# A two-layer graph attention kernel: SyncE's transfers, the moved blocks' layout, the bias loads and the order of every engine laid out anew

## The edit

- SP's slot becomes a tuple of stages, as on the other engines. The moves are cut into four stages of four DMAs by target quadrant (`to`). The new order is: quadrants 2 and 3 of `attend`; rows and bias of `norm`; moves to quadrants 1, 3 and 0 of `attend`; quadrants 0 and 1 of `project`; moves to quadrant 2; the store.
- `blocks` and `moved` swap two dimensions, so that a partition's piece in a move is 2 KB in one run where it was two runs of 1 KB.
- Each turn on DVE is done in two halves (256 columns), each after its own exponential.
- `normed` gets a buffer of its own (it lay in `blocks`), and the waits that this needed go away.
- `adj` of a graph is loaded once, into one of four bias buffers, and serves both layers: 32 loads in place of 64.
- The tuples of PE, DVE, ACT and POOL are rewritten. The start of a slot moves too, so that many stages now stand under another name for the same unit.
- `dynamic_dma_scratch_size` is halved.

The diff, cut to its core:

```diff
-        blocks = sb("blocks", [P, TILES, QUADS, MOVED * TILES * HEAD])
-        moved = sb("moved", [P, TILES, QUADS, MOVED * TILES * HEAD])
-        normed = blocks[:, :, :, :].rearrange("p a b c -> p (a b c)")[:, 0:TILES * H].rearrange(
-            "p (i c) -> p i c", i=TILES)
+        blocks = sb("blocks", [P, QUADS, TILES, MOVED * TILES * HEAD])
+        moved = sb("moved", [P, QUADS, TILES, MOVED * TILES * HEAD])
+        normed = sb("normed", [P, TILES, H])
...
-                for to in range(QUADS):
-                    for of in range(QUADS):
-                        sync.dma_start(moved[to * HEAD:(to + 1) * HEAD, :, of, :],
-                                       blocks[of * HEAD:(of + 1) * HEAD, :, to, :]).then_inc(blocks_moved[to], 16)
+                for of in range(QUADS):
+                    sync.dma_start(moved[to * HEAD:(to + 1) * HEAD, of, :, :],
+                                   blocks[of * HEAD:(of + 1) * HEAD, to, :, :]).then_inc(blocks_moved[to], 16)
...
             def slot(attend, project, output, norm):
-                if norm is not None and norm.k > 1:
-                    load_bias(norm)
...
-                if attend is not None:
-                    move_blocks(attend)
...
+                for stage, u, i in (
+                    (stack_quadrant, attend, 2), (stack_quadrant, attend, 3), (load_rows, norm, 0),
+                    (load_bias, norm, 0), (move_blocks, attend, 1), (move_blocks, attend, 3),
+                    (move_blocks, attend, 0), (stack_quadrant, project, 0), (stack_quadrant, project, 1),
+                    (move_blocks, attend, 2), (store, output, 0),
+                ):
...
-                for moves in blocks_moved:
-                    act.wait_ge(moves, u.before(2).count(16 * QUADS, 16 * QUADS))
...
-                dve.wait_ge(rowsT_ready, min(u.count(TILES, 2 * TILES), UNITS * TILES))
                 n = TILES * HEAD
-                to = blocks[:, :, :, step * n:(step + 1) * n].rearrange("p k a (q i) -> p q (k a) i", q=TILES)
...
+                for q in range(TILES):
+                    dve.wait_ge(exp_done, u.count(2 * HEADS, 2 * step + q + 1))
+                    at = step * n + q * HEAD
+                    of = prob[:, step % PROB, q, :].rearrange("p (k a i) -> p a k i", k=TILES, a=QUADS)
+                    turn = nc.vector.transpose(blocks[:, :, :, at:at + HEAD], of)
+                turn.then_inc(blocks_done, 1)
```

More of the change, by code:

```diff
@@ L85, in build @@
         rows = [sb(f"rows{i}", [P, TILES, H]) for i in range(GRAPHS)]
-        bias = [sb(f"bias{i}", [P, TILES, N]) for i in range(3)]
+        bias = [sb(f"bias{i}", [P, TILES, N]) for i in range(GRAPHS)]
         stats = sb("stats", [P, TILES, 6])
@@ L140, in build @@
         rows_loaded = [sem(f"rows_loaded{i}") for i in range(GRAPHS)]
-        bias_loaded = [sem(f"bias_loaded{i}") for i in range(3)]
+        bias_loaded = [sem(f"bias_loaded{i}") for i in range(GRAPHS)]
         blocks_moved = [sem(f"blocks_moved{i}") for i in range(QUADS)]
@@ L210, in load_weights, with load_bias, load_rows @@
                                weights[l, n].rearrange("(c p) o -> p c o", p=P)).then_inc(w_loaded[i % 4], 16)
-            def load_bias(u):
-                sync.wait_ge(neg_done, u.before(3).count(2 * HEADS, 2 * HEADS))
-                sync.dma_start(bias[u.k % 3][:, :, :],
+            def load_bias(u, _=0):
+                if u.t >= GRAPHS:
+                    sync.wait_ge(neg_done, Unit(max(2 * (u.t - GRAPHS) + 2, 3), UNITS).count(2 * HEADS, 2 * HEADS))
+                sync.dma_start(bias[u.t % GRAPHS][:, :, :],
                                adj[u.t].rearrange("(i p) k -> p i k", p=P)
-                               ).then_inc(bias_loaded[u.k % 3], 16)
-            def load_rows(u):
+                               ).then_inc(bias_loaded[u.t % GRAPHS], 16)
+            def load_rows(u, _=0):
                 sync.wait_ge(stored[u.t % GRAPHS], 16 * (u.t // GRAPHS))
@@ L243, in stack_quadrant, with store @@
                                    quad[:, q:k + 1:k - q, :]).then_inc(stacked[g], 16)
+            def store(u, _):
+                sync.wait_ge(result_done, u.count(TILES, TILES))
+                sync.dma_start(out[u.t].rearrange("(i p) c -> p i c", p=P),
+                               rows_of(u)[:, :, :]).then_inc(stored[u.t % GRAPHS], 16)
             first, second = Unit(0, UNITS), Unit(1, UNITS)
@@ L263, in slot @@
             def slot(attend, project, output, norm):
-                if norm is not None and norm.k > 1:
-                    load_bias(norm)
-                    if norm.layer == 0:
-                        load_rows(norm)
-                if attend is not None:
-                    move_blocks(attend)
[L270 to L280, removed]
+                for stage, u, i in (
[4 more added lines that the diff above has]
+                ):
+                    if u is None or stage in (load_bias, load_rows) and (u.layer == 1 or u.k < 2):
+                        continue
+                    if stage == store and u.layer == 0:
+                        continue
+                    stage(u, i)
             program(slot)
@@ L460, in slot @@
                 for stage, u, i in (
[L461 to L467, removed]
-                    (normalise, norm, 1), (rows_high, norm, 0), (copy_probT, attend, 9),
+                    (exps, output, 6), (exps, output, 7), (qk_high, attend, 2), (copy_probT, output, 5),
+                    (exps, output, 8), (exps, output, 9), (copy_probT, output, 6), (copy_probT, output, 7),
+                    (exps, output, 10), (spread_shares, output, 0), (copy_probT, output, 8), (exps, output, 11),
+                    (normalise, project, 0), (normalise, project, 1), (copy_sharesT, output, 0),
+                    (rows_high, project, 0), (copy_probT, output, 9), (rows_high, project, 1), (exps, attend, 0),
+                    (copy_probT, output, 10), (copy_probT, output, 11), (exps, attend, 1), (exps, attend, 2),
+                    (exps, attend, 3), (spread_shares, output, 1), (exps, attend, 4), (qk_high, project, 0),
+                    (copy_sharesT, output, 1), (qk_high, project, 1), (exps, attend, 5), (copy_probT, attend, 4),
                 ):
```

66 lines of the change are left out of this document (31 added, 35 removed).

## The program it belongs to

```python
h = jnp.maximum(_layernorm(x, axis=-1), 0.0)
q, k, v = h @ Wq.T, h @ Wk.T, h @ Wv.T + bv        # 12 heads of 32
scores = jnp.einsum('bqhd,bkhd->bhqk', q, k) * scale + bias
scores = jnp.where(row_nonzero, scores, -jnp.inf)
p = jnp.nan_to_num(jax.nn.softmax(scores, axis=-1))
x = x + jnp.einsum('bhqk,bkhd->bqhd', p, v).reshape(b, n, h) @ Wo.T + bo
```

## The kernel as it stood

| what | value |
|---|---|
| time, median of 3 runs | 1669.72 us (1667.43 to 1672.46) |
| the profiled execution's own time | 1675.96 us |
| its span, first to last instruction | 1674.2 us |
| busy PE, weight loads, DVE, ACT, POOL | 94%, 84%, 81%, 81%, 79% |
| mean granted TensorE clock | 0.992 |
| mean busy share of the 16 DMA engines on SP's queue | 67.8% |

### Its profile

How to read it: one execution, slowest core, us unless ns; L and a number is a source line. 1 busy time by engine, 2 the same in 40 slices (tenths; PEclk the granted TensorE clock), 3 DMA queues, 4 the chain that set the end, 5 groups by cost and what they waited for, 6 DMA issues and landing times.

```text
span 1674.2 us, 45828 instructions
## 1 busy us (share of the span) xinstructions
PE 1579.8 (94%) x13184; PEld 1406.6 (84%) x13184; DVE 1352.4 (81%) x4934; ACT 1360.3 (81%) x4297; POOL 1316.7 (79%) x1673
## 2 busy tenths in 40 slices
PE   5999999999999999999999999999999999999997
PEld 5888888888888888888888888888888888888885
DVE  6787888888788888787888888878788878878884
ACT  5887887888788888878888888878788888887885
POOL 4778788788778788787877787877887878877885
PEclk9999999999999999999999999999999999999998
DMA  8667667667667677676676776766766766767754
GB/s 242 145 149 176 156 155 176 147 165 175 145 164 165 147 175 162 152 171 145 164 172 152 168 165 150 171 157 152 176 155 156 175 148 162 172 140 172 161 126 112
DMA packets 174010, 268.62 MB, mean 160 GB/s; under 512 B 30912, under 2 KB 132800, under 8 KB 173760
## 3 DMA queue, kind: packets, MB, share of 16 engines
q1 hardware_dynamic: 173760, 265.68, 67.8%
HBM read 34.87 MB, written 12.58 MB: 28 GB/s over the span
## 4 chain that ended last, share of the span: by engine, by line
PE 38%; SPq 37%; DMA 16%; issue 5%; ACT 2%; DVE 1%; POOL 0%; ACTq 0%; POOLq 0%; DVEq 0%
SPq L234 26%; DMA stack<-split_qk 16%; PE misc_bank L720 12%; SPq L242 11%; PE score_bank L646 6%; PE misc_bank L764 4%; PE probT_bank L658 4%; PE misc_bank L739 4%; PE values_bank L666 4%; PE values_bank L675 3%; ACT prob L390 1%; ACT probT L402 1%; PE misc_bank L700 1%; PE values_bank L752 1%; DMA prob<-w0k 0%
## 5 line engine op out<-in xcount | busy, mean ns | idle before, releaser
L390 ACT ACTIVATE prob<-neg,guard 128x256 f32<-128x256 f32 x1536 | 763.0, 509 | 0.1
L541 DVE CUSTOM_DVE_ANT_0 neg<-score_bank,bias 128x256 f32<-128x256 f32 x1536 | 572.9, 414 | 44.3 <-PE score_bank L646 44.0
L309 POOL TENSOR_TENSOR half<-neg 128x256 f32<-128x256 f32 x768 | 547.9, 738 | 33.9 <-DVE guard L541 24.3
L402 ACT ACTIVATE probT<-probT_bank 128x512 f32<-128x512 f32 x512 | 298.1, 596 | 90.1 <-PE probT_bank L658 89.4
L646 PE MATMUL score_bank<-stack 96*128 96x256 f32 x1536 | 335.2, 308 | 37.6 <-DMA stack<-split_qk 32.5
L658 PE MATMUL probT_bank<-identity,prob 128*128 128x128 f32 x2048 | 311.6, 275 | 32.9 <-ACT prob L390 22.9
L390 ACT ACTIVATION_READ_ACCUMULATOR prob<-neg,guard 128x1 f32 x1536 | 308.2, 201 | 0.0
L658 PEld LDWEIGHTS probT_bank<-identity,prob 128*128 128x128 f32 x2048 | 240.5, 140 | 57.0 <-ACT prob L390 29.5
L646 PEld LDWEIGHTS score_bank<-stack 96*128 96x128 f32 x1536 | 230.8, 191 | 64.0 <-DMA stack<-split_qk 51.0
L314 POOL TENSOR_TENSOR half<-half 128x512 f32<-128x512 f32 x192 | 247.4, 1289 | 15.1
L438 ACT ACTIVATE split_qk<-misc_bank 128x512 fp32r<-128x512 f32 x192 | 114.0, 594 | 111.3 <-DMA stack<-split_qk 96.5
(11 more groups left out here) (92 smaller groups left out, 3994.9 us busy)
## 6 DMA issues: line engine op xcount, KB each, us to landing
stack<-split_qk SPq DMA_DIRECT2D x768, 192.0 KB, 4.1
moved<-blocks SPq DMA_DIRECT2D x1024, 64.0 KB, 2.0
bias<-adj SPq DMA_DIRECT2D x64, 256.0 KB, 4.2
rows<-x SPq DMA_DIRECT2D x32, 384.0 KB, 4.4
out<-rows SPq DMA_DIRECT2D x32, 384.0 KB, 4.8
neg<-w0q SPq DMA_DIRECT2D x1, 576.0 KB, 4.5
prob<-w0k SPq DMA_DIRECT2D x1, 576.0 KB, 6.9
probT<-w0v SPq DMA_DIRECT2D x1, 576.0 KB, 8.0
```

What stands on the lines that cost most here:

```text
L309: nc.gpsimd.tensor_tensor(half[:, step % GROUP, :, :], n[:, :, 0:N // 2], n[:, :, N // 2:N], ALU.add).then_inc(half_done, 1)
L390: nc.scalar.activation(prob[:, step % PROB, q, :], neg[:, step % NEG, q, :], ACT.Exp, scale=-1.0, bias=guard[step // GROUP][:, step % GROU ...
L402: nc.scalar.activation(probT[:, n % PROBT, :, :].rearrange("p a b -> p (a b)"), probT_bank[n % 2][:, :], ACT.Copy).then_inc(act_copy_done, 1)
L541: nc.vector.tensor_tensor_reduce(out=neg[:, step % NEG, q, :], in0=score_bank[step % 2][:, q * N:(q + 1) * N], in1=bias[u.k % 3][:, q, :], ...
```

## Measured

| | before | after |
|---|---|---|
| median of 4 runs each, in turn on one chip | 1671.09 us (1667.43 to 1673.21) | **1603.82 us** (1602.71 to 1605.42) |
| ratio, with its 95% interval | 1 | 0.96 [0.958, 0.9621] |
| the profiled execution's own time | 1675.96 us | 1602.71 us |

67 us were forecast off the median and 67 us went.

What follows compares the result with a forecast made beforehand. PE was held by waits for the stack (41.1 us, SP's queue) and ACT's exponentials (29.5); these 70.6 us, 76.9 over 64 slots, less 10 for new waits, give 67 off 1669.72: 1603 us, range 1566 to 1655.

Steps and rivals of the forecast that it cites:

- Four moves fewer ahead of the stack: SP's queue: 12 moves take 8.2 us before the stack copies, so PE's 41.1 us wait for the stack goes.
- The half rival: Stack copies themselves are the bound, so PE's 41.1 us wait stays and the time is 1648 us; chance 0.16.
- Step 4's exponential ahead of the split: ACT's order: exponential before `qk_high`, so PE's transposes no longer wait 29.5 us for it.
- the second loop: `qk_high` waits for the last quadrant's landing; split, stack DMAs, moves, store, issues and landing sum to 23.6 us, worst 25.4.
- The slower rival: `qk_high` waiting for quadrants 2 and 3 becomes the bound at 27.3 us a round, 1734 us; chance 0.14.
- A slot of 24.3 us, above both loops: The forecast slot length, above SP's round of moves, stack, scores and turns (22.3 us) and the split-to-landing round (23.6 us).
- New waits, 10 us: Hand-overs between ACT, DVE and PE at rows' transposes close ahead of the first queries; between 0 and 29.5, taken as 10.
- 1609 us for the profiled execution: The profiled execution's 1675.96 us less 67 us; it stood 6.2 us over the median of the runs.
- Pieces of 2 KB: nothing: SP's issue of 16 moves saves at most 0.8 us a slot, off PE's path; nothing counted.
- Bias once a graph: nothing: 32 loads of 256 KB fall away where SP waited anyway; nothing counted.
- `normed` alone: nothing: No large wait of ACT or DVE on the shared buffer was listed, so its own buffer counted nothing.
- Half turns, 0.4 us a slot: DVE's four turns, each done as two halves, cost 0 to 0.6 us more a slot; 0.4 taken.

Runs made afterwards that it cites:

- run 2: The changed kernel with SP's old order (loads, all 16 moves, quadrants 0 to 2, store, quadrant 3): 1678.11 us, ratio 1.0026.
- run 1: The kernel before with SP's new order of stages and nothing else: 1925.31 us, ratio 1.1497.
- run 3: The changed kernel with ACT's `qk_high` put back ahead of step 4's exponential: 1665.63 us, ratio 0.9949.
- run 4: The kernel before with SP's new order and `normed` in a buffer of its own, its sharing waits removed: 1705.05 us, ratio 1.018.
- run 5: The changed kernel with two `split_qk` buffers, layer 1 reading layer 0's low weight parts to make room: 1577.58 us, ratio 0.9418.
- e4: The changed kernel with moves in 64 pieces of 1 KB again, half turns kept: 1608.62 us, ratio 0.9611.
- e8: The changed kernel with the bias loaded for every unit into one of three buffers: 1606.56 us, ratio 0.9597.
- run 8: The changed kernel with both row transposes together on PE and `rows_low` ahead of `scale_heads` on DVE: 1600.52 us, ratio 0.9556.

## Review

### Why the prediction was right, step by step

- **Four moves fewer ahead of the stack, 41.1 us.** Right, and shown by run 2. 12 moves took 7.53 and 8.24 us for the 8.2 of the sum, SP idles ahead of quadrant 0, and PE's wait for the stack is gone in runs 1, 3 and 4 too, which have SP's new order. The half rival, copies as the bound, falls: same copies, other order, 71 us more (1.0026 less 0.96, of 1671). The Trainium skill (DMA: Bandwidth & Descriptors, "Issuing engines are not separate DMA queues"), quoted for it, says that issue time is usually small relative to the DMA itself. Taken one by one this trace does not contradict it, and the prediction's "disagrees" goes too far: in the changed kernel a move's issue took 0.59 us (median) against 2.0 us to its landing, a stack DMA's 0.63 against 3.7. But 28 issues in one queue filled more than 21 of 25.31 us, and their order alone was worth 71 us.
- **Step 4's exponential ahead of the split, 29.5 us.** Right in kind, mis-sized as a part. Undone alone it costs 58 us (0.9949 less 0.96, of 1671). The prediction priced it by its wait before the change; but the old place also makes the second loop 1.1 us longer (run 3), and there PE then waits in every slot. The two terms are not shares of one sum: SP's order without the engines' is a loss (runs 1 and 4), the engines' orders without SP's give nothing (run 2), and both together 67 us.
- **The second loop, 23.6 us, the nearest.** The loop was named rightly and summed 0.7 us too short. In the mean of 57 rounds it is 24.34 us: the split 7.66 for 7.4, the issues up to the second six stack DMAs 8.30 for 8.0, five more 3.77 for 4.0, the landing with its gaps 4.61 for 4.15. The landing is the term that was most mis-sized, and the one that varies: 5.93 in the round shown. The sum took it from one row, and kept the longest of the earlier trace rows, 5.7, for the worst case. So the loop was the bound in part of the slots. The slower rival is this loop at 27.3 us; it got as far as 25.57 us in one slot, and cost (24.36 - 23.94) x 64 = 27 us, by run 5 0.96 less 0.9418, 30 us.
- **A slot of 24.3 us, above both loops.** The slot came out, 24.36 us, but not as it was summed. The prediction had it as PE's own, with the loops below it. Run 5 shows PE's own at 23.94 us; the other 0.42 us are the second loop. PE's own was taken too long and the loop too short, and that the two errors met at 24.3 us is luck.
- **New waits, 10 us.** Too low: 20.8 and 16.2 us among the weight loads, 37 us. The 16.2 us are the hand-over that this term was meant for; the 20.8 us are the second loop again (run 5). That the total still came out has a reason in the rows that the prediction left aside. Its 41.1 and 29.5 us are waits of weight loads. In the table of waits before, 112 to 1600 us, the matmuls themselves stood less for the same two:

```profile
PE score_bank L646 <- DMA stack<-split_qk: 25.0, 51, 1.7
PE probT_bank L658 <- ACT prob L390: 22.9, 30, 1.5
```

The table by stretch, before and after (length, busy PE, ...):

```profile
112.00:1600.00 1488.00, 1428.45 (x12030) 1273.74 (x12029) 1222.38 (x4492) 1228.82 (x3910) 1191.63 (x1516) 1.00 0.69 161
```

```profile
112.00:1550.00 1438.00, 1419.46 (x12168) 1287.51 (x12167) 1253.53 (x4786) 1252.09 (x3957) 1211.23 (x1537) 1.00 0.72 163
```

Before, 1488 us are 58.3 slots of 25.52 us; after, 1438 us are 59 of 24.36. Over 59 slots 1.16 x 59 = 68.4 us went, for the 60.6 (70.6 less 10) of the sum, before it was scaled to the whole span. By the rows that the sum used it would be far less: 70.6 us and the 8.9 of `copy_probT` went, 37 less 2.7 came, and the guard's row grew by 17.0, which leaves 28 us. By the matmuls' rows it is 44 us: all that are listed make 58.7 us before and 14.3 after. The rest is in PE's busy time, which fell from 1428.45 / 58.3 = 24.50 to 1419.46 / 59 = 24.06 us a slot, 26 us in 59: the prediction had said that a late matmul hides under the modelled end of the one before, and yet counted listed waits alone. So the new waits were undercounted by 27 us, and what went by 35, and that these nearly cancel is luck too. What hid where in PE's busy time the trace cannot tell.
- **1609 us for the profiled execution.** It took 1602.71. The forecast from the median, 1603, fits 1603.82 in part because the profiled execution before stood 6.2 us over its median and the one after 1.1 us under.
- **Pieces of 2 KB: nothing.** Right (`e4`). The views of the moves' line, before and after, min/median/max of an issue in ns:

```profile
L234 SPq DMA_DIRECT2D moved<-blocks x1024: 585/597/2040, 38.2 to 1655.9; - x171
```

```profile
L232 SPq DMA_DIRECT2D moved<-blocks x1024: 507/591/1989, 41.5 to 1583.0; - x171
```

597 ns with 64 pieces, 591 with 32; `e4`, with 64, has 597 as well. The sentence of the Trainium skill (Perfetto Trace Analysis, "What 'DMA-bound' means") that large descriptors are what matter is not borne out between pieces of 1 and 2 KB, the only two tried here: what mattered was how many issues stand ahead of the awaited one.
- **Bias once a graph: nothing.** Right (`e8`).
- **`normed` alone: nothing.** No run gives it to the kernel before, where no large wait asks for it; in the change it is not nothing. Its cover was that no move is late; SP's new order takes that cover away, and then the shared buffer is worth 220 us (runs 1 and 4). It is a condition of the change. The prediction should have asked which reader of the moves waits for quadrant 2's.
- **Half turns, 0.4 us a slot.** 188.9 less 173.5 is 15.4 us, 0.24 a slot, within 0 to 0.6. The first loop, which holds the turns, has slack for it; no run undoes the half turns alone:

```profile
L549 DVE STREAM_TRANSPOSE blocks<-prob 128x256 f32<-128x256 f32 x512 | 188.9, 416 | 1.6 <-ACT prob L389 1.1 <-issue 0.5
```

### What to carry to other kernels

Where an engine's queue of DMA issues is on the chain, write the slot down as loops, with each issue as a term: the order of the issues was worth more here than the size of their pieces (4%, against nothing for pieces twice as long). Where a loop that the new order makes longer comes near the next bound, price its landing by the spread and not by one row: slots that come out long are not paid back by short ones, since those stop at the other bound. And ask for each moved DMA who else waits for it. Parts of a reordering are not shares of a gain: SP's order alone lost 15%, or 2% with the buffer it needs, the other orders without SP's gave nothing, and an edit that takes work off an engine (run 8) shortened the mean slot by 0.05 us with the loop behind it and by 0.13 once that had room. A sum that comes out is not yet a sum that was right: ask of each term by itself what a run can show.

### What the runs showed of the hardware that was not expected

TensorE's granted clock fell in run 1. Its table by stretch, 2 us each (length, busy PE, PEld, DVE, ACT, POOL, clock):

```profile
790.00:792.00 2.00, 1.95 (x14) 1.71 (x12) 0.98 (x2) 0.20 (x1) 1.92 (x4) 1.00 0.90 178
792.00:794.00 2.00, 0.00 (x0) 0.00 (x0) 0.78 (x4) 0.00 (x0) 1.84 (x3) 1.00 0.66 148
794.00:796.00 2.00, 0.54 (x3) 0.57 (x4) 0.00 (x0) 1.30 (x2) 1.50 (x3) 0.82 1.01 296
796.00:798.00 2.00, 2.00 (x11) 2.00 (x10) 0.56 (x1) 1.11 (x3) 0.00 (x0) 0.50 0.94 187
```

The granted clock still was 1.00 from 792 to 794 us, in which PE had no matmul. It was 0.82 in the next 2 us, which have three, and then 0.50, which is the lower level, 1.2 GHz. Four transposes of the probabilities (L658) took 0.60 us at 791.11 and 1.06 us at 796.13. The mean clock over the run was 0.922, against 0.997 after the change. So this wait of PE costs more than itself. As an estimate: for the same matmuls PE was busy 1665.3 us in run 1 and 1593.4 us in run 4 (mean clock 0.993), so up to 72 of the 220 us between them are the clock.

A store's issue took 0.58 us (median of 32) where it follows four moves, 0.92 us where it followed nine stack DMAs before, and 0.91 us in run 2, which differs from the changed kernel in SP's order alone. So the same issue takes longer behind the stack DMAs; why is not shown.
